# Fifty extra identity transposes on TensorE in the first 15 microseconds of a transformer block

## The diff under test

After the identity matrix has been loaded, and ahead of the wait for the first modulation weights, TensorE transposes the identity 26 times into a bank of PSUM that nothing uses yet. Behind the transposes of batch 0's input it does the same 24 times. The wait for the identity moves to the front of TensorE's stream. Nothing reads what these transposes write.

```diff
+            def transpose_identity(n):
+
+                for _ in range(n):
+                    pe.transpose(ps[:, GATE_BANK, 0:P], ident[:], ident[:])
+
+            pe.wait_ge(S["ident_loaded"], 16)
+            transpose_identity(26)
             pe.wait_ge(S["c_silu"], 1)
             pe.wait_ge(S["wmod1_loaded"], 16)
             modulations((0, 1), 0, "mod1_ps")
...
                 take("T1", b)
-                if b == 0:
-                    pe.wait_ge(S["ident_loaded"], 16)
                 pe.wait_ge(S["xn_done"], b + 1)
...
                 t1(i + 3)
+                if i + 3 == 0:
+                    transpose_identity(24)
                 t2(i + 1, 0)
```

## What the kernel has to compute

```python
mod = (_silu(L0_c) @ L0_wmod).reshape(L0_c.shape[0], 6, 1, -1)
sa, ca, ga, sb, cb, gb = (mod[:, 0], mod[:, 1], mod[:, 2], mod[:, 3], mod[:, 4], mod[:, 5])
ga = (2 * (ga >= 0) - 1) * jnp.maximum(jnp.abs(ga), 0.25)
gb = (2 * (gb >= 0) - 1) * jnp.maximum(jnp.abs(gb), 0.25)
h = _layernorm(x, axis=-1) * (1 + ca) + sa
x = x + ga * _L0_attn_ref(h, ...)      # q, k, v = h @ Wq, h @ Wk, h @ Wv; rotary; decayed linear attention; rms norm; @ Wo
h = _layernorm(x, axis=-1) * (1 + cb) + sb
x = x + gb * _L0_ffn_ref(h, ...)       # base product, and the two best of 8 experts of rank 16
```

## The kernel as it stood

| | |
|---|---|
| time, median of 3 runs | 291.43 us (290.87 to 291.45) |
| the profiled execution's own time | 291.31 us |
| its span in the profile | 289.5 us |
| TensorE (PE) busy | 266.0 us, 92% |
| VectorE (DVE) busy | 221.9 us, 77% |
| ScalarE (ACT) busy | 165.7 us, 57% |
| GpSimd (POOL) busy | 198.6 us, 69% |
| chain of waits, by engine | PE 69%, DVE 9%, issue 8%, POOL 6%, ACT 3%, DMA 2% |

### Its profile

The page is one execution under the profiler, slowest core; times in us unless marked ns, Lnnn a source line. Parts: engine busy times, 40 slices in busy tenths (PEclk is TensorE's granted clock), DMA queues, the critical chain, the costliest instruction groups (busy, mean ns, idle before and its releaser), DMA issues.

```text
span 289.5 us, 14554 instructions
## 1 busy us (share of the span) xinstructions
PE 266.0 (92%) x5992; PEld 233.8 (81%) x5992; DVE 221.9 (77%) x659; ACT 165.7 (57%) x402; POOL 198.6 (69%) x314
## 2 busy tenths in 40 slices
PE   1499889999999999999999999999999998997873
PEld 1487668897888889898998989898999887896763
DVE  2656978868677796878878796879696978799991
ACT  2546375573777766756665849484655454545620
POOL 4645847647767877767777788576676757689743
PEclk9999999999999999999999999999999999999999
DMA  7966320000000010001111111111020111202132
GB/s 222 361 210 182 117 80 5 20 5 24 8 16 17 25 31 17 29 12 44 37 38 41 38 43 38 38 42 39 5 67 12 51 28 45 74 20 91 64 103 72
DMA packets 17041, 17.45 MB, mean 60 GB/s; under 512 B 2624, under 2 KB 16064, under 8 KB 16976
## 3 DMA queue, kind: packets, MB, share of 16 engines
q1 hardware_dynamic: 15536, 16.32, 17.8%
q10 hardware_dynamic: 1440, 0.21, 0.4%
HBM read 12.29 MB, written 4.23 MB: 57 GB/s over the span
## 4 chain that ended last, share of the span: by engine, by line
PE 69%; DVE 9%; issue 8%; POOL 6%; ACT 3%; DMA 2%; POOLq 1%; SPq 0%; DVEq 0%; ACTq 0%
PE ps L265 42%; PE ps L268 19%; PE ps L357 4%; PE ps L320 2%; DMA X<-in_x 2%; PE ps L472 2%; DVE state L965 1%; POOL h2Tlo L788 1%; POOL X L817 1%; ACT h2T L564 1%; POOL rstd L736 1%; PE ps L439 1%; DVE z L1066 1%; DVE pT L983 1%; POOL nmr L738 1%
## 5 line engine op out<-in xcount | busy, mean ns | idle before, releaser
L265 PE MATMUL ps<-wqkv_hi,hThi 128*128 128x512 f32 (+1 forms) x128 | 47.4, 370 | 0.0
L265 PE MATMUL ps<-wqkv_lo,hThi 128*128 128x512 f32 (+1 forms) x128 | 44.2, 345 | 0.0
L265 PE MATMUL ps<-wqkv_hi,hTlo 128*128 128x512 f32 (+1 forms) x128 | 44.1, 344 | 0.0
L983 DVE TENSOR_TENSOR pT<-ps,dmask 128x1024 f32<-128x1024 f32 x32 | 37.6, 1216 | 2.2 <-PE ps L265 2.2
L767 POOL TENSOR_TENSOR kd<-qk,kdecay 64x256 f32<-64x256 f32 (+1 forms) x32 | 19.8, 620 | 19.5 <-issue 16.1
L654 ACT ACTIVATE sqr<-ps 128x512 f32<-128x512 f32 x16 | 9.6, 598 | 40.1 <-PE ps L268 40.1
L614 ACT ACTIVATE qk<-ps 128x256 f32<-128x256 f32 x32 | 12.4, 387 | 33.0 <-DVE rots L932 33.0
L754 POOL TENSOR_TENSOR qk<-rotc,rots 128x256 f32<-128x256 f32 x32 | 23.4, 733 | 9.5 <-DVE rots L932 9.5
L733 POOL TENSOR_SCALAR neg<-mv 128x2 f32<-128x2 f32 x32 | 8.3, 258 | 30.0 <-DVE mv L897 29.4
L268 PEld LDWEIGHTS ps<-pT,v 64*32 64x32 f32 x2048 | 22.2, 105 | 8.0 <-issue 7.2
L810 POOL TENSOR_TENSOR X<-X,up 128x512 f32<-128x512 f32 x16 | 20.4, 1273 | 11.8 <-DVE up L1016 11.8
(11 more groups left out here) (109 smaller groups left out, 812.9 us busy)
## 6 DMA issues: line engine op xcount, KB each, us to landing
X<-in_x SPq DMA_DIRECT2D x16, 256.0 KB, 3.6
out<-X SPq DMA_DIRECT2D x16, 256.0 KB, 2.2
gate_a<-gates_dram SPq DMA_DIRECT2D x16, 128.0 KB, 2.9
gate_b<-gates_dram SPq DMA_DIRECT2D x16, 128.0 KB, 3.0
wmod<-in_wmod SPq DMA_DIRECT2D x1, 1024.0 KB, 9.8
wqkv<-in_wqkv SPq DMA_DIRECT2D x1, 768.0 KB, 7.4
wmod<-in_wmod SPq DMA_DIRECT2D x1, 512.0 KB, 4.1
dmask<-in_dmask SPq DMA_DIRECT2D x1, 512.0 KB, 10.6
```

Source lines behind the costliest of these rows:

```text
L265: return pe.matmul(out, lhsT, rhs, start=start, stop=stop)
L983: dve.tensor_tensor(pT[t][:].rearrange("p r n x q -> p r (n x q)"), scores_ps[:, :, t * NH * 2 * C:(t + 1) * NH * 2 * C], dmask[:], ALU.mu ...
```

## Timing with the edit

Run time went up by 1.3%.

With the change the kernel takes 295.06 us (median of 4 runs, 294.74 to 295.67), against 291.44 us for the kernel before on the same chip: a ratio of 1.0127 with a 95% interval of 1.0099 to 1.0155. It is 3.6 us slower, well outside the forecast's range. The profiled execution took 295.18 us, with a span of 293.4 us.

A forecast was written before the change was run, and what follows sets the result against it. The prediction took TensorE, busy 92% of the span, to bound the kernel, with GpSimd and VectorE limiting the early gain to 1.15 us: 291.43 - 1.15 = 290.3 us, range 289.1 to 291.9.

The forecast's parts named there:

- The faster start: At TensorE's start: transposes in two idle stretches raise its pace early, so it reaches the gates 2.5 to 2.8 us earlier.
- little of it survives: In batch 0: waits on VectorE and GpSimd leave little over a third; scores start at about 28.65 us instead of 29.80.
- The 1.15 us should last to the end: From batch 0's scores on: their 1.15 us lead lasts, since TensorE is busy 92% of the span.
- The strongest way to slower: In the first 26 transposes: clock does not rise, projections end 1.3 us late, 292.7 us; chance of slower 0.16.

## Afterwards

### Why the prediction was wrong

**The main cause.** The forecast was 290.3 us, from 289.1 to 291.9; the kernel took 295.06 us, against 291.44 before. The traces show 48 packets of 16.4 KB on the instruction queue while the program runs, for TensorE's 12,424 records, and after the change TensorE stops 13 times by 0.3 us or more, always at the same position modulo 256 of its stream (192 or 193); the kernel before has five such stops, at the same position. The 99 instructions that the change adds in front of the loop move the ends of these blocks to places where TensorE stands until 2.2 to 2.8 us after the start of a packet. Twelve of the 13 are inside the 128 passes that multiply the masked scores with the values. In the eight batches from 109 to 224 us a block's end now falls behind the 112th to the 122nd of these passes, where six of eight stop; in the kernel before it falls behind the 34th to the 43rd, without a stop of 0.3 us. A batch with such a stop takes 16.2 us instead of 15.6, and a lead of 1.1 us at 29 us has become a lag of 3.8 us at 248 us. The same shift made with 25 small products of the identity, which nothing reads, instead of the transposes took 295.21 us, 1.0136 times the kernel before, and the change filled up with 39 small products to almost a whole block (255 instructions) took 290.77 us, 1.0017 times. The shift alone makes the loss, and a shift by a block takes it away again.

**The faster start was right.** By a clock that rises the forecast means the doubling of the passes' pace, which the kernel before shows at about 20 us: 512-column passes every 0.43 us ahead of it, twelve 256-column passes in 1.42 us behind it. It let the pace rise during the first 26 transposes, so that the modulations behind them take 1.85 us and the 24 fit in front of batch 1's transposes. The identity landed at 2.65 us, where the forecast had it near 3, and the 26 ended at 7.4, where it had 7.5 to 8.5. The modulations took 1.86 us, and the 24 took 2.78 us and ended 0.3 us before batch 1's transposes at 12.47. These came 1.7 us earlier than the forecast took them to, so the later modulations began 3.9 us earlier (17.64 against 21.52) and not 2.5 to 2.8. When the pace rises isn't fixed, though: in the run with 39 small products more, which come behind them, the same 26 transposes all ran slowly (a step of 0.21 us), the pace rose at 8.7 us instead of 6.1, and the later modulations began 2.65 us earlier. The granted clock of 1.00 that the kernel before has in every stretch is no reading for the time of the slow pace: the record of the granted clock begins only with the fast pace, at 6.1 us with the change and at 19.9 us in the kernel before. Where it is on record, its value and the pace go together: with 64 small products and no transposes it was 0.50 for 3.4 us in the profiled execution, and the 256-column passes then came every 0.21 us instead of 0.12.

**That little of it survives was right too.** The forecast let the statistics of batch 3's input and the decayed keys on GpSimd hold the state back, and put the scores of batch 0 at 28.65 us. They started at 28.68. The steps on the way agree too: TensorE waited 2.56 us, until 23.88, for the rotations that GpSimd finishes, the products of the decayed keys began at 26.44 (26.35 in the forecast) and the state's steps at 27.10 (27.05).

**"The 1.15 us should last to the end" failed.** This was the forecast's last step, on the lead of batch 0's scores. The argument was that TensorE is busy 92% of the span, so that an earlier start moves everything behind it by as much. It took the rest of the stream as unchanged, and so put the cost of 99 more instructions in front of it at nothing. The work of the rest was unchanged, but not its position in the blocks of 256, and 4.9 us were lost from 28.7 us on. With that position set back to within one instruction of where it was, the run of 290.77 us had no stop of 0.3 us or more behind 83 us.

**Little or nothing of the gain is left without the shift either.** With the change and 39 small products more, which fill its 99 instructions up to 255, the scores of batch 0 led by 0.99 us, but the median was that of the kernel before within the interval of the ratio, 0.9978 to 1.0056: at most 0.6 us of a gain. In its profiled execution, against that of the kernel before, the lead was 0.46 us at 120 us, 0.21 at 198 us and 0.56 in the last batch. By 120 us 0.5 us of the lead was lost. The four stops at block ends between 33 and 84 us took 2.20 us in sum in this execution and 1.78 in that of the kernel before, 0.4 us more; whether they made the loss, and what made the rest, isn't settled.

**The strongest way to slower was another one.** The forecast's was that the clock doesn't rise in the first 26 transposes and the projections end late, for 292.7 us. The pace doubled at 6.1 us, behind the sixteenth of the 26 (a step of 0.21 us up to there, 0.11 from there on), and the values behind the projections began 3.9 us early (16.22 against 20.10). Nothing in the forecast spoke of TensorE's instructions and when they arrive, though the profile's page of the kernel before has 48 packets on the queue q8 of the kind "instruction", and its waits have 1.1 us without a releaser in these same products.

**Left open.** What sets the moment at which a block's transfer starts wasn't tried. In the five traces it starts at different times, from 1.8 us ahead of the moment when TensorE begins the block before it to 4.3 us behind that, and at a stop TensorE goes on 2.2 to 2.8 us after that start. So the block that ends at 143.26 after the change, 4.10 us long with a packet that starts 1.87 us after its beginning, has a stop at its end, and the one that ends at 140.87 in the kernel before, 4.29 us long with a packet 0.54 us after its beginning, has none. After the change two of the eight batches from 111 to 224 us have the block's end at the same bad place without a stop; in both the packet started within 1 us of the beginning of the block before, while at five of the six stops it started 1.3 us or more behind it.

### What to carry to other kernels

In a long unrolled program with bursts of short instructions, treat instructions added or removed ahead of them as a change of its own: here 100 more, of products that nothing reads, gave 1.0136 times the time. Number the stream, see whether the waits that have no releaser stand at one place of it modulo 256, as they did here, and where in the bursts that place falls. An end in the burst can be harmless: here one behind some 40 of 128 passes was, and one behind some 115 mostly was not. Before a small edit is judged by its time, fill its instruction count up to a whole block and compare again: here that was the difference between 1.0127 and 1.0017. Compare the length of the loop's body with that of the blocks: here it has 765 instructions, 3 less than three blocks, and after the change the same place fell late in the 128 passes in all eight batches from 109 to 224 us, six times with a stop.

### What the runs showed of the hardware

That the arrival of its instructions would hold TensorE up was not expected. The 128 passes and their weight loads are 256 instructions in 1.51 us. After the change a 16.4 KB packet of the instruction queue took 0.88 to 1.47 us itself (0.96 in the median), and TensorE resumed 2.2 to 2.8 us after the packet had started. There were 48 packets for 12,424 records, 259 for each, and 49 in the runs with 255 more instructions than the kernel before. Most ends of a block passed without a stop in the kernel before: it has five stops at its 47 block ends that have a packet. In the dense passes after the change most ends stopped TensorE, by 0.4 to 0.7 us from pass to pass.

Once a long stop was followed by a lower clock. In the profiled execution of the kernel before with 64 small products of the identity, two passes each, and no transposes, TensorE stood still for 1.88 us at a block's end until 36.12 us. From 37.4 to 40.8 us the granted clock was then 0.50, with 1.00 ahead of it and behind it, and 256-column passes came every 0.21 us instead of 0.12.

The small products also go with an earlier rise of TensorE's pace: with 64 of their passes in front of the first modulations and 64 behind batch 0's transposes, the 512-column passes ran at the fast pace from 16.9 us instead of about 20, and the record of the granted clock begins there too, with 1.00.
